# A recurrent cell phase written out in full, with its input parts split into pieces and warm products in the drain

**Profile.** The page is one execution under the profiler, slowest core; times in us unless marked ns, Lnnn a source line. Parts: engine busy times, 40 slices in busy tenths (PEclk is TensorE's granted clock), DMA queues, the critical chain, the costliest instruction groups (busy, mean ns, idle before and its releaser), DMA issues.

```text
span 2209.6 us, 97293 instructions
## 1 busy us (share of the span) xinstructions
PE 2097.1 (95%) x43488; PEld 1360.0 (62%) x43621; DVE 1617.6 (73%) x2715; ACT 957.1 (43%) x1608; POOL 1206.5 (55%) x1337
## 2 busy tenths in 40 slices
PE   4899999999999999999999999999999899999997
PEld 2566666666666666666666666666666654545553
DVE  4888888888888888888888888888888422424333
ACT  1455555555455554545555554545455211111100
POOL 3776676767766676767767677666777200000000
PEclk9999999999999999999999999999999759999868
DMA  3001011010110001110111100110100000000000
GB/s 103 32 23 41 32 61 51 32 41 23 69 51 32 32 32 61 47 46 23 41 56 45 42 32 37 55 51 32 41 32 32 31 1 1 5 1 5 0 5 5
DMA packets 22504, 76.39 MB, mean 35 GB/s; under 512 B 3537, under 2 KB 5074, under 8 KB 21842
## 3 DMA queue, kind: packets, MB, share of 16 engines
q1 hardware_dynamic: 22098, 70.30, 8.4%
HBM read 18.91 MB, written 1.05 MB: 9 GB/s over the span
## 4 chain that ended last, share of the span: by engine, by line
PE 89%; DVE 5%; issue 3%; ACT 2%; POOL 1%; SPq 0%; DMA 0%; DVEq 0%; POOLq 0%
PE big L435 25%; PE big L487 14%; PE big L444 8%; PE low L501 8%; PE low L541 7%; PE big L688 7%; PE big L463 7%; PE big L693 4%; PE low L551 3%; PE big L457 2%; ACT gates L859 2%; DVE hist L1115 1%; PE low L516 1%; PE low L510 1%; DVE new_part L1113 1%
## 5 line engine op out<-in xcount | busy, mean ns | idle before, releaser
L435 PE MATMUL big<-wqkv_s,x 128*128 128x512 f32 x1152 | 567.7, 623 | 13.9 <-issue 7.6
L328 POOL TENSOR_TENSOR rot<-rot 128x1024 f32<-128x1024 f32 x192 | 453.2, 2360 | 197.2 <-DVE rot L962 197.2
L347 POOL TENSOR_TENSOR rot<-rot,rn 128x1024 f32<-128x1024 f32 x192 | 365.2, 1902 | 11.3
L487 PEld LDWEIGHTS big<-v,probT 32*32 32x32 f32 x24576 | 269.8, 104 | 144.1 <-issue 140.1
L487 PE MATMUL big<-v,probT 32*32 32x64 f32 x24576 | 337.5, 223 | 16.5 <-issue 11.9
L435 PEld LDWEIGHTS big<-wqkv_s,x 128*128 128x128 f32 x1152 | 202.9, 192 | 203.8 <-issue 176.2
L961 DVE TENSOR_TENSOR rot<-big,tab 128x1024 f32<-128x1024 f32 x192 | 231.9, 1208 | 89.9 <-ACT sq L756 83.3
L756 ACT ACTIVATE sq<-big 128x1024 f32<-128x1024 f32 x192 | 196.3, 1022 | 224.1 <-PE big L435 224.1
L1112 DVE SCALAR_TENSOR_TENSOR kept_part<-gates,hist 128x8 f32<-128x8 f32 x256 | 42.9, 168 | 276.7 <-ACT gates L859 270.2
L688 PEld LDWEIGHTS big<-hist,cellh 128*128 128x128 f32 x1024 | 159.1, 215 | 134.8 <-DVE hist L1115 127.5
L353 POOL TENSOR_TENSOR prob<-prob,rs 128x1024 f32<-128x1024 f32 x96 | 182.6, 1902 | 104.4 <-DVE rs L990 104.3
(11 more groups left out here) (121 smaller groups left out, 2726.7 us busy)
## 6 DMA issues: line engine op xcount, KB each, us to landing
kT<-kT SPq DMA_DIRECT2D x48, 512.0 KB, 3.0
v<-v SPq DMA_DIRECT2D x48, 512.0 KB, 2.9
wqkv_s<-wk SPq DMA_DIRECT2D x6, 512.0 KB, 4.5
wqkv_s<-wq SPq DMA_DIRECT2D x6, 512.0 KB, 3.5
wqkv_s<-wv SPq DMA_DIRECT2D x6, 512.0 KB, 3.5
wo_s<-wo SPq DMA_DIRECT2D x6, 512.0 KB, 3.5
w_s<-w SPq DMA_DIRECT2D x6, 341.0 KB, 3.4
w_s<-w SPq DMA_DIRECT2D x6, 192.0 KB, 2.6
```

The lines of the kernel that those rows point to most:

```text
L328: pool.tensor_tensor(rot[:, buf, :], rot[:, buf, :], rot2[:, buf, :], ALU.add).then_inc(s["add_" + name], 1)
L347: pool.tensor_tensor(kv_order(rot[:, buf, :]), kv_order(rot[:, buf, :]), rn[:, t, :].unsqueeze(2).broadcast_to([P, HEADS, DH]), ALU.mult). ...
L435: mm = pe.matmul(big[:, slot, 512 * half:512 * half + 512], x[:, g, 2 * c + w].rearrange("p b i -> p (b i)"), wqkv_s[:, INNER * k + 512 * ...
L487: mm = pe.matmul(big[32 * row:32 * row + 32, slot, 256 * b + 64 * q:256 * b + 64 * q + 64], probT[32 * b:32 * b + 32, w, h % 2, h // 2, ha ...
```

**Timings so far.**

- median of three runs: 2219.48 us (2210.3 to 2220.15)
- profiled execution, its own time: 2211.61 us
- span in the profile: 2209.6 us
- mean granted TensorE clock: 0.960 of full
- TensorE busy: 2097.1 us (95%)
- VectorE busy: 1617.6 us (73%)
- GpSimd busy: 1206.5 us (55%)
- ScalarE busy: 957.1 us (43%)

**Reference program.**

```python
x = x + ffn(modulated(x, cond, L0_cond_weight), ...)   # six layers of attention and feed-forward
# cell: h is 8 x 128, one step after the other
def step(h, xt):
    m = concat([xt, h], -1) @ weight + bias            # 256 -> 256
    g = sigmoid(m[:, :128] + 1.0)
    c = tanh(m[:, 128:])
    h_new = g * h + (1.0 - g) * c
    return h_new, h_new
ys = scan(step, cond, x over time)
# then blocks of 32 of ys and of the weight are rounded to a 6-bit grid with a scale each
x = x + quantised(ys) @ quantised(L1_ffn_weight).T + L1_ffn_bias
```

**Modification.** The cell is written out over all 256 steps on TensorE, ScalarE and VectorE, without loops. The states of all steps are kept in one buffer, a view of one that only the layers use, in place of a buffer of 65 states that is copied back to its start after each 64 steps. The bias, scaled as before, is put on the diagonal of a 128 x 128 matrix for each half, and the bias product multiplies this with a full tile of ones. Each input part is four pieces (two bias products, two products with x), one each at steps 4, 6, 8 and 10 and at steps 40, 42, 44 and 46; none is made for a fifth chunk. A step that has other work on TensorE runs fewer warm products. In the last iteration of the drain 15 warm products are added between the steps of the feed-forward network; ahead of the cell the first two bias products and eight warm products are issued before the wait for the last x. The output layer comes two steps later.

```diff
-        cellb = sb("cellb", [1, 2 * D])
-        ones = sb("ones", [1, TB * B])
-        hist = sb("hist", [P, CH + 1, B])
+        cellb = sb("cellb", [P, 2])
+        cell_diag = sb("cell_diag", [P, 2 * D])
+        ones = sb("ones", [P, TB * B])
+        h0 = sb("h0", [P, B])
...
+        hist = sq[:].rearrange("p k x -> p (k x)").rearrange("p (t b) -> p t b", b=B)
...
+            def warm(n):
+
+                for _ in range(n):
+                    pe.matmul(big[:, 1, 512:1024], id_b[:], mask[:, 0].rearrange("p h j -> p (h j)"),
+                              start=True, stop=True)
...
                     project_out(t)
+                if i == N + 1:
+                    pe.wait_ge(s["sub0"], after(N - 1))
+                    warm(3)
                 if b is not None:
...
                     centre(t)
                     if starts(t):
                         biases(t)
+                if i == N + 1:
+                    warm(2)
                 if b is not None:
                     attend(0, 2, 0, 1, b)
                 if t is not None:
                     variance(t)
+                if i == N + 1:
+                    warm(3)
                 if b is not None:
                     attend(0, 2, 1, 0, b)
                 if a is not None:
...
                     widen(1, t)
+                if i == N + 1:
+                    warm(4)
                 if a is not None:
                     scores(0, 1, 1, a)
                 if t is not None:
                     widen(2, t)
+                if i == N + 1:
+                    warm(3)
...
+            def input_bias(blk, half):
+                out = big[:, 0, 512 * blk:512 * blk + 512].rearrange("p (t q b) -> p t q b", q=2, b=B)[:, :, half, :]
+                pe.matmul(out, cell_diag[:, D * half:D * half + D], ones[:].rearrange("p (t b) -> p t b", b=B),
+                          start=(half == 0), stop=False, skip_group_check=True)
+
             def input_part(k, blk, half):
-
                 out = big[:, 0, 512 * blk:512 * blk + 512].rearrange("p (t q b) -> p t q b", q=2, b=B)[:, :, half, :]
-                pe.matmul(out, cellb[:, D * half:D * half + D], ones[:].rearrange("p (t b) -> p t b", b=B),
-                          start=(half == 0), stop=False, skip_group_check=True)
-                pe.matmul(out, cellx[:, D * half:D * half + D],
-                          xf[:, :, bass.ds(k * CH + TB * blk, TB)].rearrange("p b t -> p t b"),
+                t0 = k * CH + TB * blk
+                pe.matmul(out, cellx[:, D * half:D * half + D], xf[:, :, t0:t0 + TB].rearrange("p b t -> p t b"),
                           start=False, stop=False, skip_group_check=True)
 
-            def turn_states(j):
-
-                return pe.matmul(big[:, 1, P * j:P * j + P], hist[:, 1 + 16 * j:17 + 16 * j, :].rearrange(
+            def input_piece(k, blk, piece):
+                if piece < 2:
+                    input_bias(blk, piece)
+                else:
+                    input_part(k, blk, piece - 2)
+
+            def turn_states(k, j):
+                return pe.matmul(big[:, 1, P * j:P * j + P], hist[:, k * CH + 16 * j:k * CH + 16 * j + 16, :].rearrange(
                     "p t b -> p (t b)"), half_id[:], start=True, stop=True, skip_group_check=True)
...
-            def cell_steps(k, before):
-
-
-                for t in range(CH):
-                    blk = t // TB
-                    n = k * CH + t
-                    cols = [512 * blk + 16 * (t % TB) + 8 * half for half in range(2)]
-                    if t == 0 and before is not None:
-                        pe.wait_ge(hist_kept, k)
-
-                    pe.wait_ge(h_ready, n + 1)
-                    for half in range(2):
-                        mm = pe.matmul(big[:, 0, cols[half]:cols[half] + B], cellh[:, D * half:D * half + D],
-                                       hist[:, t, :], start=False, stop=True, skip_group_check=True)
-                    mm.then_inc(cell_mm, 1)
-                    for _ in range(STEP_WARMERS):
-
-                        pe.matmul(big[:, 1, 512:1024], id_b[:], mask[:, 0].rearrange("p h j -> p (h j)"),
-                                  start=True, stop=True)
-                    if t == 0 and before is not None:
-
-                        turn_states(3).then_inc(y_tr, 1)
-                    if t in (TB // 2, TB // 2 + 1):
-
-                        input_part(k, 1, t - TB // 2)
-                    if t in (TB + TB // 2, TB + TB // 2 + 1):
-
-                        nxt = (k + 1) % NC if isinstance(k, int) else pe.snap((k + 1) % NC)
-                        input_part(nxt, 0, t - TB - TB // 2)
-                    if t in (20, 36, 52):
-
-                        pe.wait_ge(h_ready, k * CH + t - 3 + 1)
-                        pe.wait_ge(q_at, QSTEPS * (k + 1))
-                        turn_states((t - 20) // 16)
-                    if t == TURN_AT:
-                        if before is None:
-                            pe.wait_ge(q_at, QSTEPS)
-                            pe.transpose(big[:, 2, 0:P], qz[:, 0:4, :].rearrange("p k j -> p (k j)"),
-                                         id_f[:]).then_inc(y_tr, 1)
-                        else:
-                            turn_quantised(before)
-                    if before is not None and OUT_AT <= t < OUT_AT + 4:
-                        output(before, t - OUT_AT)
-
-
             pe.wait_ge(dve_at, CELL_AT)
+            for half in range(2):
+                input_bias(0, half)
+            warm(8)
             pe.wait_ge(xf_ready, 3 * NC * NG)
             for half in range(2):
                 input_part(0, 0, half)
-            cell_steps(0, None)
-            with pe.Fori(1, NC) as k:
-                cell_steps(k, k - 1)
-            pe.wait_ge(h_ready, NC * CH + 1)
-            turn_states(3).then_inc(y_tr, 1)
+            for n in range(T):
+                k, t = n // CH, n % CH
+                at = 512 * (t // TB) + 16 * (t % TB)
+                pe.wait_ge(h_ready, n + 1)
+                for half in range(2):
+                    mm = pe.matmul(big[:, 0, at + B * half:at + B * half + B], cellh[:, D * half:D * half + D],
+                                   hist[:, n - 1, :] if n > 0 else h0[:], start=False, stop=True,
+                                   skip_group_check=True)
+                mm.then_inc(cell_mm, 1)
+                warmers = STEP_WARMERS
+                if t == 0 and k > 0:
+                    turn_states(k - 1, 3).then_inc(y_tr, 1)
+                    warmers -= 1
+                if t in (4, 6, 8, 10):
+                    input_piece(k, 1, (t - 4) // 2)
+                    warmers -= 2
+                if t in (40, 42, 44, 46) and k + 1 < NC:
+                    input_piece(k + 1, 0, (t - 40) // 2)
+                    warmers -= 2
+                if t in (20, 36, 52):
+                    pe.wait_ge(q_at, QSTEPS * (k + 1))
+                    turn_states(k, (t - 20) // 16)
+                    warmers -= 1
+                if t == TURN_AT:
+                    if k == 0:
+                        pe.wait_ge(q_at, QSTEPS)
+                        pe.transpose(big[:, 2, 0:P], qz[:, 0:4, :].rearrange("p k j -> p (k j)"),
+                                     id_f[:]).then_inc(y_tr, 1)
+                        warmers -= 1
+                    else:
+                        turn_quantised(k - 1)
+                        warmers -= 2
+                if k > 0 and OUT_AT <= t < OUT_AT + 4:
+                    output(k - 1, t - OUT_AT)
+                    warmers -= 1
+                warm(warmers)
+            pe.wait_ge(h_ready, T + 1)
+            turn_states(NC - 1, 3).then_inc(y_tr, 1)
             turn_quantised(NC - 1)
...
-            with act.Fori(0, NC) as k:
-                for t in range(CH):
-                    act.wait_ge(cell_mm, k * CH + t + 1)
-                    act.activation(gates[:, t % 2, :], big[:, 0, 512 * (t // TB) + 16 * (t % TB):
-                                                           512 * (t // TB) + 16 * (t % TB) + 16],
-                                   ACT.Tanh).then_inc(gate_ready, 1)
+            for n in range(T):
+                t = n % CH
+                at = 512 * (t // TB) + 16 * (t % TB)
+                act.wait_ge(cell_mm, n + 1)
+                act.activation(gates[:, t % 2, :], big[:, 0, at:at + 2 * B], ACT.Tanh).then_inc(gate_ready, 1)
...
-            link(dve.tensor_scalar(cellb[:, 0:D], cellb[:, 0:D], 1.0, 0.5, ALU.add, ALU.mult))
+            link(dve.tensor_scalar(cellb[:, 0:1], cellb[:, 0:1], 1.0, 0.5, ALU.add, ALU.mult))
+            for half in range(2):
+                link(dve.tensor_scalar(cell_diag[:, D * half:D * half + D], id_f[:], cellb[:, half:half + 1], None, ALU.mult))
...
-                dve.wait_ge(h_ready, (k + 1) * CH + 1)
-                dve.tensor_copy(hist[:, 0, :], hist[:, CH, :]).then_inc(hist_kept, 1)
-                dve.wait_ge(hist_kept, k + 1)
-
-            cell_steps(0, None)
```

(62 more changed lines are left out.)

**Effect.** Change in run time: -1.5%.

| | before | after |
|---|---|---|
| median of the runs | 2216.52 us (2210.3 to 2220.15, 4 runs) | 2177.02 us (2172.63 to 2180.51, 4 runs) |
| ratio to before, 95% interval | | 0.9853 [0.9811, 0.9896] |
| span of the profiled execution | 2209.6 us | 2178.7 us |
| cell, first to last state update, from the trace | 413.6 us | 371.3 us |
| of that at half clock, from the trace | 104 us | 14 us |

The change made the kernel faster by 1.5%, 39.5 us by the medians (the kernel before has a fourth run here). A ratio compares a kernel's executions with those of the kernel before on the same occasion, without the few that were over 1.5% above their kernel's fastest, and since the kernel before had medians of 2216.52, 2208.54 and 2214.37 us on the three occasions, I compare experiments with each other by their ratios, taken of 2216.52 us.

What follows compares the result with a forecast made beforehand. The prediction took the recurrent cell's serial steps, lengthened by input parts on TensorE and by half-clock stretches, as what the change acts on: 16 + 22 - 2 = 36 us off 2219.5, about 2183 us, range 2166 to 2222.

Steps and rivals of the forecast that it cites:

- gains of 16 and 22 us: Cell: 16 us from input products in their own steps, 22 us of 25 back from steps at half clock.
- 16 us forecast: Cell's input parts: sixteen steps cost 1.25 us more each, up to 20 us; split pieces lose 4, gaining 16 us.
- the bias piece fits into a step: Cell's split input steps: the bias product takes the place of two warm products and adds no time.
- the 0.3 us estimated: Cell's split input steps: each x product leaves about 0.3 us over, fourteen times, 4 us.
- 22 us forecast back: Cell's two half-clock stretches: 30 us lost, 5 already counted as input parts; of 25 us, 22 come back.
- the late low stretch: Start of the cell's last quarter, clock 0.50: begins where the loop turns back, and the loop goes away.
- the step that failed: Last quarter of the cell: low clock tied to the loop's turn, removed with the loop; part of 22 us back.
- Of the drain the mechanism: Start of the cell: low clock follows the drain's gaps, which warm products now fill; part of 22 us back.
- plain step of 1.43 us: Cell at full clock: a step without input part takes 1.43 us (1878.40 less 1876.97).
- 2 us for all of this: Drain and start: added warm products and two more VectorE operations may cost 2 us.
- The strongest way to the other side: Cell: fewer warm products leave half the steps at 2.0 us, about 2251 us; slower by over 0.5% given 0.11.

**Why the prediction was right, and where its reasons were not.**

The time was forecast at 2183 us with a range of 2166 to 2222, and 2177.02 us was measured. That the sum came so near is luck in part: it gave the return of the clock to the wrong part of the change, the clock, the input parts and the turns gave some 16 us more in the traces than the forecast gains of 16 and 22 us, and two losses that it did not have, of 13 and about 12 us, outweighed that. The span is 30.9 us shorter in the two traces, where 36 were forecast.

**The main cause of the measured gain is the bias product over all 128 rows.** With only the one-row bias put back into the changed kernel the time was 2220.25 us, a ratio of 1.0007 [0.9967, 1.0047] to the kernel before, where the change has 0.9853 [0.9811, 0.9896]: 34 us lost, so the rest of the change together gains nothing without it. The reason is the granted clock of TensorE: in that trace it fell to 0.50 behind the one-row products at each of the seven places where they stand in the cell, and 140 us of the cell's 407 us ran at half clock, against 14 us of 371 with the diagonal. At half clock a step takes 1.95 us instead of 1.43. The one-row form does this together with the thinner steps: with one-row products behind all three warm products, as whole input parts at their old steps, the clock fell at two of seven places only, and with the full-height bias at none, in thin steps or full ones. The parts of the gain by the ratios: with whole input parts and the one-row bias, all else as changed, 0.9964 [0.9928, 1.0]; with the diagonal added 0.9888 [0.9822, 0.9953], 17 us less; with the parts split as well 0.9853, 8 us less. Neighbouring intervals overlap, so the 17 and the 8 are rough sizes. TensorE was busy in over 7 of the 8 us before each of the seven falls, so a glance at the busy share does not warn of them. The Trainium skill, "TensorE: Matmul & The Clock Gate", section "HAM oscillation", puts such falls down to idle gaps of the engine; these traces do not agree for this case, since the first two falls came with TensorE busy for 7.37 and 7.25 of 8 us and no gap over 0.16 us.

**The input parts: 16 us forecast, and 8 to 11 us found for splitting them.** With whole input parts at their old steps and everything else as changed, the time was 2185.93 us, 8.9 us more than with the split ones (8 by the ratios, within their intervals); in the traces at full clock the input steps cost 12 us against 1. The direction was right, and so was that the bias piece fits into a step; the x piece left 0.08 us over and not the 0.3 us estimated. What was mis-sized is that the forecast priced the input step as a whole: 0.37 us of its 2.68 us were due to the one-row form (2.31 us with the diagonal in the same place). The Trainium skill, "TensorEngine Tiling (Array Packing)", section "Key Properties", says that changing the tiling mode drains TensorE. The trace fits that in sign: the one-row product was issued 0.73 us after the start of three warm products where the full one was issued after 0.64, and the x product behind it also came later. That a one-row product counts as another tiling mode no run here shows. Splitting alone did not help: with the one-row bias the split pieces took 2220.25 us and the whole parts 2204.34.

**The clock: 22 us forecast back, and about 29 us came back in the trace, but by another way.** The forecast gave the late low stretch to the loop's turn, which goes away, and the first to the drain. The first of these is the step that failed. With the loops written out and nothing else changed the time was 2210.1 us, ratio 0.9993 [0.9951, 1.0035]: the falls at the turns were gone, but falls came at other steps, behind the one-row input parts, and 62 us of the cell still ran at half clock. With the loops written out, it is the full-height bias that keeps the later falls away: with it none came at the input steps, whole or split. What the turns add in the kernel before is not settled: its two later falls did begin right behind a turn, one of them at 1985.7 us, where VectorE had just stood idle for 3.2 us and TensorE for 2.07 us, and no run had turns and a full-height bias together. Of the drain the mechanism was right and its worth stays open: without the 15 and 8 warm products the cell began at half clock, but came back at step 16, which cost 9 us in that trace. The time was 2178.12 us, 1.1 us more than with them, which the spread of the runs does not tell apart.

**Missing: writing out costs 13 us.** The forecast took its plain step of 1.43 us from the first 64 steps, which were written out already; the loop's 192 steps took 1.364 us. Written out, VectorE's first operation of a step has two waits ahead of it, for the state and for the gates. In the trace a semaphore instruction then starts 0.07 us ahead of the operation in each of the 256 steps. With the wait for the state left out, which the gates imply, that instruction is gone, the step was 1.363 us and the time 2163.47 us, 13.6 us less than the changed kernel (18 by the ratios). So part of the gain was given away in the same edit.

**Missing: the layers end later.** The layers ended 14.2 us later than before. In the four traces with the diagonal they end at 1784.7 to 1788.4 us, in the four with the one-row bias at 1770.5 to 1781.3. Some 2.4 us of it are at the very start, where VectorE waits for the loads. Its first operation before and after:

```profile
12.51 0.17 DVE L875 TENSOR_SCALAR cnd<-cnd 128x8 f32<-128x8 f32 x1 [12.51 <-DMA sc_s<-scales]
```

```profile
15.13 0.17 DVE L889 TENSOR_SCALAR cnd<-cnd 128x8 f32<-128x8 f32 x1 [15.13 <-DMA sc_s<-scales]
```

All four traces with the diagonal have 14.9 to 15.1 us here, all four without 12.5 to 12.8. The bias is loaded as 128 rows of two numbers instead of one row of 256, which is the one load that differs in shape between them; two of the four traces without differ from the changed kernel and its whole-part form in nothing but the bias, so the delay comes with that edit, but the load was not tried by itself. Two operations for the diagonal add 0.6 us. The rest of the 9 us between the groups goes with more time at half clock ahead of the drain, up to 1720 us (48 to 65 us against 31 to 44), and stays open. The warm products in the drain are not the cause: without them the layers ended at 1786.0 us. The forecast had 2 us for all of this.

**The strongest way to the other side did not happen**: the forecast feared that fewer warm products, in the split steps, would fail to bring a low clock back, and with the full-height bias they did not make it fall. But its picture, a cell with low stretches in every quarter and no gain, is what the same pieces gave with a one-row bias.

**What to carry to other kernels.**

Where warm products keep TensorE's clock up in a latency-bound phase, look at the shape of the other products that stand among them: a product over one row of the array can cost more than its time, above all where it takes the place of warm products. Putting the bias on a diagonal to use all rows gave 34 us here by the ratios, with no change in the number of products. When a loop is written out, compare a plain step of both forms before and after, and look at how many semaphores the first operation behind the slowest wait has to wait for. Test such parts one by one: here splitting the input helped only together with the full-height bias.

**What the runs showed of the hardware.**

A one-row float32 product of 256 columns with its x product behind it cost 0.37 us more than a 128-row one (2.68 against 2.31 us a step), at full granted clock. Behind one-row products with one warm product beside them the granted clock fell to 0.50 at seven of seven places in one trace, with TensorE busy for 7.37 and 7.25 of the 8 us before the first two falls; behind three warm products it fell at two of seven in each of two traces, and at none of six in the kernel before. A second semaphore wait ahead of a VectorE operation delayed it by 0.07 us, though its semaphore had been raised long before. A turn of the loop left VectorE idle for 3.2 us ahead of its first operation, for which the profile shows no other releaser than issue, and TensorE for 2.07 us ahead of its first products of the next step:

```profile
1982.14 0.17 DVE L1135 COPY hist<-hist 128x8 f32<-128x8 f32 x1
1985.52 0.17 DVE L1112 SCALAR_TENSOR_TENSOR kept_part<-gates,hist 128x8 f32<-128x8 f32 x1 [3.20 <-issue]
1986.02 1.02 PE L688 MATMUL big<-hist,cellh 128*128 128x8 f32 x4 [2.07 <-DVE hist L1115]
```

The copy is the last operation of the second quarter in the kernel before, the row below it the first of the third, and the last row is TensorE's next products.
